# Key weights load third, the second half of x is normalised ahead of the bound, and two value products and the second bound move into step 0

**Trace summary.** The page is one execution under the profiler, slowest core; times in us unless marked ns, Lnnn a source line. Parts: engine busy times, 40 slices in busy tenths (PEclk is TensorE's granted clock), DMA queues, the critical chain, the costliest instruction groups (busy, mean ns, idle before and its releaser), DMA issues.

```text
span 162.8 us, 3901 instructions; the slowest of 8 cores (160.0 to 162.8 us)
## 1 busy us (share of the span) xinstructions
PE 141.2 (87%) x1576; PEld 93.5 (57%) x1576; DVE 85.6 (53%) x171; ACT 94.0 (58%) x170; POOL 24.3 (15%) x64
## 2 busy tenths in 40 slices
PE   6995998999889797897989889898979799999780
PEld 2453673346544454454755667674868668899530
DVE  0454622996475787877586763253536244431231
ACT  3424546465699987977876858941732941224422
POOL 7526030010010101101031010001500003000031
PEclk9999999999999999999999999999999999999955
DMA  4999999920000000000000000000000000000001
GB/s 116 230 290 251 273 343 273 280 91 0 0 4 2 4 0 4 0 4 4 0 2 4 0 4 4 0 4 0 0 2 4 0 2 4 0 0 0 4 0 64
DMA packets 6274, 9.23 MB, mean 57 GB/s; under 512 B 752, under 2 KB 5232, under 8 KB 6000
## 3 DMA queue, kind: packets, MB, share of 16 engines
q1 hardware_dynamic: 5696, 8.63, 17.9%
q10 hardware_dynamic: 560, 0.35, 1.3%
HBM read 8.71 MB, written 0.26 MB: 55 GB/s over the span
## 4 chain that ended last, share of the span: by engine, by line
PE 57%; DVE 13%; ACT 12%; DMA 7%; issue 6%; POOL 2%; SPq 1%; DVEq 0%; POOLq 0%; ACTq 0%
PE ps L384 35%; DMA wkv<-in_Wkv 7%; DVE mm L1056 7%; ACT probs L838 5%; PE ps L548 5%; PE ps L666 4%; PE ps L529 2%; PE ps L500 2%; PE ps L702 1%; PE ps L566 1%; PE ps L640 1%; ACT kst L795 1%; ACT qm L829 1%; SPq L269 1%; PE ps L692 1%
## 5 line engine op out<-in xcount | busy, mean ns | idle before, releaser
L838 ACT ACTIVATE probs<-ps,unfit 128x512 f32<-128x512 f32 x64 | 40.6, 687 | 9.6 <-PE ps L529 9.4
L1056 DVE TENSOR_REDUCE mm<-ps 128x2 f32<-128x1024 f32 x32 | 38.8, 1219 | 11.0 <-PE ps L500 10.3
L548 PE MATMUL ps<-probs,v 128*32 128x128 f32 x512 | 20.4, 278 | 2.1 <-ACT outT L844 1.8
L702 PE MATMUL ps<-ones_b 128*128 128x512 bf16 x50 | 14.9, 440 | 1.2 <-POOL ones_b L300 1.2
L384 PE MATMUL ps<-tok,wff 128*128 128x128 f32 x128 | 15.7, 277 | 0.0
L548 PEld LDWEIGHTS ps<-probs,v 128*32 128x32 f32 x512 | 12.2, 109 | 5.9 <-ACT probs L838 3.1
L384 PEld LDWEIGHTS ps<-tok,wff 128*128 128x128 f32 x128 | 15.1, 192 | 0.5 <-issue 0.2
L500 PE MATMUL ps<-kst,qst 64*128 64x512 f16 x64 | 12.1, 386 | 1.8 <-DVE mm L1056 0.5
L887 ACT ACTIVATE kst<-ps,cols 128x128 f32<-128x128 f32 x16 | 5.0, 364 | 13.6 <-PE ps L384 13.6
L529 PE MATMUL ps<-qm,kst 64*128 64x128 f16 x256 | 12.6, 217 | 0.2 <-ACT probs L838 0.2
L529 PEld LDWEIGHTS ps<-qm,kst 64*128 64x128 f16 x256 | 8.4, 94 | 4.3 <-ACT probs L838 1.2
(11 more groups left out here) (173 smaller groups left out, 232.6 us busy)
## 6 DMA issues: line engine op xcount, KB each, us to landing
wff<-in_Wff SPq DMA_DIRECT2D x1, 2048.0 KB, 16.0
x<-in_x SPq DMA_DIRECT2D x4, 256.0 KB, 6.6
wkv<-in_Wkv SPq DMA_DIRECT2D x2, 512.0 KB, 11.6
wff<-in_Wff SPq DMA_DIRECT2D x1, 1024.0 KB, 17.7
rows<-in_rows SPq DMA_DIRECT2D x1, 640.0 KB, 14.1
sel<-in_sel SPq DMA_DIRECT2D x1, 544.0 KB, 11.5
wo<-in_Wo SPq DMA_DIRECT2D x2, 256.0 KB, 10.0
wq<-in_Wq ACTq DMA_DIRECT2D x1, 256.0 KB, 9.2
```

The source lines that it names most:

```text
L548: mm_ = eng.matmul(ps[VPAD * h:VPAD * h + VPAD, PV, P * (k % 2):P * (k % 2) + P], v1[:, key, HG * G + h, :], probs[:, half, h, P * kc:P * ...
L702: eng.matmul(ps[:, bank_, :], ones_b[:, :], ones_b[:, :].unsqueeze(1).to_broadcast([P, HALF, P]), start=True, stop=True)
L838: eng.activation(probs[:, half, HP * t + q, :], ps[:, ST_BANKS[n % len(ST_BANKS)], :], ACT.Exp, scale=unfit[:, 0:1]).then_inc(exp_done, 1)
L1056: eng.tensor_reduce(mm[:, k % 2, blk, q, :], ps[:, bank(u):bank(u) + 2, :], AX.X, ALU.max).then_inc(slot_of(u), 1)
```

**Timings so far.**

| | before |
|---|---|
| median of 3 runs | 164.95 us (164.87 to 165.37) |
| the profiled execution: time, span of its slowest core | 164.66 us, 162.8 us |
| TensorE busy (matmul) | 141.2 us, 87% of the span |
| ScalarE busy | 94.0 us, 58% |
| VectorE busy | 85.6 us, 53% |
| GpSimd busy | 24.3 us, 15% |
| TensorE's share of the chain that ended last | 57% |

**Computes.**

```python
def attention(x, ctx, Wq, Wkv, Wo, bo):          # 16 heads of 16
    q = x @ Wq
    k, v = jnp.split(ctx @ Wkv, 2, axis=-1)
    out = lowmem_attention(heads(q), heads(k), heads(v))   # softmax(q k / 8) v
    return batch_to_heads(out) @ Wo + bo

def layer0(x, context):                          # x: 2 x 1024 x 256, context: 2 x 77 x 256
    x = attention(ln32(x, ln1_s, ln1_b), ln32(x, ln1_s, ln1_b), Wq1, Wkv1, Wo1, bo1) + x
    x = attention(ln32(x, ln2_s, ln2_b), context, Wq2, Wkv2, Wo2, bo2) + x
    return geglu_ff(ln32(x, ln3_s, ln3_b), Wff1, bff1, Wff2, bff2) + x

x = layer0(x, ctx_1024)
x = layer1(x, ctx_1024, ctx_1024)                # single-head attention, then an RMS norm
```

**Patch.**

- The load of Wkv1 is split in two. The key half is issued third, after the first half of x, the value half after all of x.
- The second half of x is normalised (`normed`) before the first bound (`tops`), and its turning (T1 1) and the first key product come before the query product. Two new lists, DRAINED_FIRST and DRAINS, let ScalarE and VectorE drain the second half's T1 before the first KP.
- VP 0 goes behind KS 1; VP 1 and the second `squares` go to the end of set-up. VP 2, VP 3 and `tops` 1 move from set-up and the start of step 0 into the quarters of step 0.
- The squared weights are kept in two places, so the second set can be written earlier or later without the first.
- The weighing of a half of the keys waits only for that half's value products. One less warming product runs ahead of `tops` 0, and none ahead of QP.

```diff
@@ -124,7 +124,7 @@
         ln_sq = sb("ln_sq", [P, 8])
         wide = sb("wide", [P, 2, NC, P], BF16)
 
-        w_sq = probs[:, 0, :, :].rearrange("p h n -> p (h n)").bitcast(BF16)[:, 0:4 * NC * D].rearrange("p (n c x) -> p n c x", n=2, c=NC)
+        w_sq = [t.bitcast(BF16)[:, 0:2 * NC * D].rearrange("p (c x) -> p c x", c=NC) for t in (probs[:, 0, :, :].rearrange("p h n -> p (h n)"), tok_flat)]
         ctx_sq = sb("ctx_sq", [P, NC, CTX], BF16)
         top, fit, fit_i, unfit = sb("top", [P, 5]), sb("fit", [P, 4]), sb("fit_i", [P, 4], I32), sb("unfit", [P, 2])
 
@@ -140,7 +140,7 @@
         ps = ctx.enter_context(nc.psum_tensor("ps", [P, 8, BLK], F32))
 
 
-        w_in = {n: sem(f"{n}_in") for n in ("x0", "x1", "x2", "x3", "cols", "consts", "wq1", "wkv1", "sel", "ctx", "w2", "wl1", "rows", "wo", "wff1", "wff2")}
+        w_in = {n: sem(f"{n}_in") for n in ("x0", "x1", "x2", "x3", "cols", "consts", "wq1", "wk1", "wv1", "sel", "ctx", "w2", "wl1", "rows", "wo", "wff1", "wff2")}
         pool_done = sem("pool_done")
         slot_full, slot_free = [sem(f"slot_full{i}") for i in range(4)], [sem(f"slot_free{i}") for i in range(4)]
         dve_step = sem("dve_step")
@@ -170,8 +170,10 @@
         def s_units(k, which):
             return [("S", k, u) for u in which] if k < STEPS else []
 
-        SETUP = [("T1", 0, 0), ("T1", 0, 1), ("tops", 0), ("QP",), ("normed",), ("KP", 0, 0), ("VP", 0), ("T1", 1, 0), ("T1", 1, 1), ("VP", 1), ("KP", 0, 1), ("QS", 0), ("KS", 0), ("KS", 1), ("squares", 1)]
-        SETUP += s_units(0, (0, 1)) + [("KP", 1, 0)] + s_units(0, (2, 3)) + [("KS", 2), ("KP", 1, 1), ("KS", 3)] + s_units(1, (0,)) + [("tops", 1), ("VP", 2)]
+        SETUP = [("T1", 0, 0), ("T1", 0, 1), ("normed",), ("tops", 0), ("KP", 0, 0), ("T1", 1, 0), ("T1", 1, 1), ("QP",), ("KP", 0, 1), ("QS", 0), ("KS", 0), ("KS", 1), ("VP", 0)]
+        SETUP += s_units(0, (0, 1)) + [("KP", 1, 0)] + s_units(0, (2, 3)) + [("KS", 2), ("KP", 1, 1), ("KS", 3)] + s_units(1, (0,)) + [("VP", 1), ("squares", 1)]
+
+        DRAINED_FIRST = (("T1", 1, 0), ("T1", 1, 1))
 
         LEAVING = [("QM", 0), ("QS", 1), ("KS", 4)] + s_units(1, (1,))
 
@@ -187,7 +189,7 @@
 
 
 
-        EXTRA = {(0, 0): [("VP", 3)], (0, 1): [("KS", 5)], (0, 3): [("KS", 6)], (1, 0): [("KS", 7)],
+        EXTRA = {(0, 0): [("VP", 2)], (0, 1): [("KS", 5)], (0, 2): [("tops", 1)], (0, 3): [("VP", 3), ("KS", 6)], (1, 0): [("KS", 7)],
                  (4, 3): [("TA", 0, 0)], (5, 0): [("K2P",), ("O", 0, 0)], (5, 1): [("K2S",)], (5, 3): [("ON", 0, 0), ("V2",), ("T2", 0)], (6, 0): [("Q2P", 0)], (6, 1): [("Q2S", 0, 0), ("Q2S", 0, 1)],
                  (6, 2): [("S2", 0, 0), ("S2", 0, 1)], (6, 3): [("QM2", 0, 0), ("QM2", 0, 1)], (7, 0): [("ST2", 0, 0), ("ST2", 0, 1)],
                  (7, 1): [("L1K", 1), ("PV2", 0)], (7, 2): [("TO2", 0)], (7, 3): [("TA", 0, 1), ("L1K", 0), ("O", 0, 1)]}
@@ -213,7 +215,10 @@
         SCHEDULE += [(("attended",), 0)] + [(u, 0 if u[0] in UNRINGED else 3) for u in AFTER]
 
 
-        WARM = {("tops", 0): 4, ("QP",): 1, ("TA", 1, 0): 2, ("O", 1, 0): 2, ("T2", 1): 2, ("T3", 1): 2, ("LT", 1): 2, ("LV", 1): 1}
+        WARM = {("tops", 0): 3, ("TA", 1, 0): 2, ("O", 1, 0): 2, ("T2", 1): 2, ("T3", 1): 2, ("LT", 1): 2, ("LV", 1): 1}
+
+        first_key, drains = [u for u, _ in SCHEDULE].index(("KP", 0, 0)), [u for u, _ in SCHEDULE if u not in DRAINED_FIRST]
+        DRAINS = drains[:first_key] + list(DRAINED_FIRST) + drains[first_key:]
 
         RING, held = {}, [0] * 4
         turn_of = 0
@@ -267,7 +272,9 @@
             x_v = a["x"].rearrange("(t p) d -> p t d", p=P)
             for i in range(KT // 2):
                 eng.dma_start(x[:, 2 * i:2 * i + 2, :], x_v[:, 2 * i:2 * i + 2, :]).then_inc(w_in[f"x{i}"], 16)
-            eng.dma_start(wkv1[:, :, :], chunks(a["Wkv1"])).then_inc(w_in["wkv1"], 16)
+                if i == 1:
+                    eng.dma_start(wkv1[:, :, 0:D], chunks(a["Wkv1"])[:, :, 0:D]).then_inc(w_in["wk1"], 16)
+            eng.dma_start(wkv1[:, :, D:2 * D], chunks(a["Wkv1"])[:, :, D:2 * D]).then_inc(w_in["wv1"], 16)
             eng.dma_start(sel[:, :, :], a["sel"]).then_inc(w_in["sel"], 16)
             eng.dma_start(ctxT[:, :, :], chunks(a["ctxT"])).then_inc(w_in["ctx"], 16)
             eng.dma_start(wq2[:, :, :], chunks(a["Wq2"])).then_inc(w_in["w2"], 16)
@@ -398,7 +405,7 @@
                 eng.wait_ge(w_squared, n + 1)
                 for i, w in ((0, slice(0, D)), (1, slice(D, 2 * D))):
                     lhs = wide[:, n, :, :] if (n, i) != (1, 1) else None
-                    mm_ = product(ps[:, bank(u, i), 0:D], [(ones_b[:, :] if lhs is None else lhs[:, c, :], w_sq[:, n, c, w]) for c in range(NC)])
+                    mm_ = product(ps[:, bank(u, i), 0:D], [(ones_b[:, :] if lhs is None else lhs[:, c, :], w_sq[n][:, c, w]) for c in range(NC)])
                 if n == 1:
                     mm_ = product(ps[:, bank(u, 1), D:D + CTX], [(ones_b[:, :], ctx_sq[:, c, :]) for c in range(NC)])
                 return mm_
@@ -413,13 +420,14 @@
 
             def KP(u):
                 _, o, i = u
-                eng.wait_ge(w_in["wkv1"], 16)
+                eng.wait_ge(w_in["wk1"], 16)
                 for c in range(NC):
                     emptied(eng, ("T1", i, c))
                 return product(ps[:, bank(u), :], [(wkv1[:, c, P * o:P * o + P], xT[:, c, BLK * i:BLK * i + BLK]) for c in range(NC)])
 
             def VP(u):
                 _, i = u
+                eng.wait_ge(w_in["wv1"], 16)
                 for c in range(NC):
                     emptied(eng, ("T1", i // 2, c))
                 for t in range(2):
@@ -535,10 +543,11 @@
                 G = k % GROUPS
                 if kcs[0] == 0:
                     eng.wait_ge(exp_done, st_unit(k, HG * (half + 1)))
+                if kcs[0] == 0:
+                    eng.wait_ge(pool_done, CONSTS_SET)
+                    for n in range(2 * half, 2 * half + 2):
+                        emptied(eng, ("VP", n))
                 if half == 0 and kcs[0] == 0:
-                    eng.wait_ge(pool_done, CONSTS_SET)
-                    for n in range(KT // 2):
-                        emptied(eng, ("VP", n))
                     if k >= 1:
 
                         eng.wait_ge(out_copied, k)
@@ -749,13 +758,13 @@
 
                 if n == 0:
                     eng.wait_ge(w_in["wq1"], 16)
-                    eng.wait_ge(w_in["wkv1"], 16)
+                    eng.wait_ge(w_in["wk1"], 16)
                 else:
                     eng.wait_ge(w_in["w2"], 32)
                     eng.wait_ge(w_in["ctx"], 16)
                     eng.activation(ctx_sq[:, :, :], ctxT[:, :, :], ACT.Square)
-                eng.activation(w_sq[:, n, :, 0:D], (wq1, wq2)[n][:, :, :], ACT.Square)
-                eng.activation(w_sq[:, n, :, D:2 * D], (wkv1, wkv2)[n][:, :, 0:D], ACT.Square).then_inc(w_squared, 1)
+                eng.activation(w_sq[n][:, :, 0:D], (wq1, wq2)[n][:, :, :], ACT.Square)
+                eng.activation(w_sq[n][:, :, D:2 * D], (wkv1, wkv2)[n][:, :, 0:D], ACT.Square).then_inc(w_squared, 1)
 
             def T1(u):
 
@@ -928,7 +937,7 @@
             eng.wait_ge(shift_done[0], 1)
             normed(range(2, HALF))
             squares(0)
-            for u, _ in SCHEDULE:
+            for u in DRAINS:
                 if u[0] == "squares":
                     squares(u[1])
                 elif u[0] == "normed":
```

**Predicted.** The prediction had three engines taking turns at setting the pace. From 164.95 us it took 0.5 us gained in set-up and added 1.3 us lost in step 0: about 165.7 us, range 163.5 to 167.1 us.

**Effect.** Change in run time: +1.4%.

The changed kernel took 166.55 us (median of 14 runs) against 164.72 us before (median of 14 runs). The ratio is 1.014, with a 95% interval from 1.0105 to 1.0175, so the change costs about 2.3 us; the ratio leaves out disturbed runs that the medians still contain. The forecast was 165.7 us, slower.

What follows compares the result with a forecast made beforehand.

Steps and rivals of the forecast that it cites:

- x lands later: Set-up: last quarter of x lands about 1 us later behind 256 KB more; second half's shift at about 15.9 us, not 14.92.
- The first score reduction 2.5 us earlier: Set-up: second key product starts near 20.3 us instead of 23.3 us, so score reductions start about 2.5 us earlier.
- About 0.5 us of the gain left at the end of set-up: End of set-up: second squares on ScalarE precede the first max-augmented queries, leaving about 0.5 us of the 1.7 us gain.
- 1.3 us lost in step 0 after idle time has taken its part: Step 0: added value product (1.96 us of TensorE) and bound chain (about 2.4 us on VectorE) cost 1.3 us net.
- the wait that the forecast named: Step 0: bound chain of about 2.4 us on VectorE precedes a score tile whose bank the next key selection needs.
- The way named to the other side: Step 0's idle time absorbs value product and bound almost whole; set-up's 1.7 us remain, giving 163.3 us; chance of faster 0.28.

**Why the prediction was right in sign and range, and where a step missed.**

The direction held, and the time lay inside the stated range (166.55 us measured, 163.5 to 167.1 us forecast), near its slow end. The forecast loss was 0.8 us and the measured one about 2.3 us: the term for step 0 was mis-sized by more than a factor of two. The smaller term, the gain in set-up, came out near its size for a reason other than the one given.

**The main cause.** The change moves work from set-up into step 0, the first of the eight steps: one value product more, and the second bound (`tops` 1: three small products on TensorE, then a chain of nine small VectorE operations, 2.4 us in all). Step 0 becomes 3.12 us longer by it (from 13.30 to 16.42 us between the first exponential and the first copy of a step's output, on every core to within 0.03 us), while set-up ends only 0.74 us earlier. With these moves alone, and the loads and the early order as before, the kernel took 1.2% more than before (interval 0.4 to 2.0%); with the early part alone, and step 0 as before, it took the same time (ratio 1.0002). The change as a whole costs 1.4%.

**x lands later: held.** The prediction had the second half's shift 1 us later because 256 KB more land ahead of it. The median of eight cores went from 13.71 to 14.89 us, 1.2 us later; with the loads and the early order put back and the moves kept, it was 13.74 us. The scale behind it was forecast 1.25 us later and came 1.4 us later (16.24 to 17.67 us).

**The first score reduction 2.5 us earlier: 1.8 us.** The direction held. It is not a gain of work, however. With the early part alone (key weights third, second half of x ahead of the bound, step 0 as before) the first reduction came 1.7 us earlier and the first exponential 0.57 us later, because one value product (1.96 us of TensorE) had only moved from ahead of the first reduction to behind it. On TensorE the early order brings a wait of its own: the first key product waits for an eviction that VectorE makes only after the statistics of the late x. In the changed kernel the profile shows that wait on seven of the eight cores, with 0.31 to 1.69 us; in its timeline of core 5, set-up, it is 1.34 us:

```profile
13.66 1.96 PE L391 MATMUL ps<-xT,wkv 128*128 128x512 f32 x4 [1.34 <-DVE xT L1002]
```

**About 0.5 us of the gain left at the end of set-up: 0.74 us.** The size held in part by luck. The forecast had the gain come from the early landing of the key weights, by which set-up's last TensorE products would end 1.7 us earlier. The last product for the max-augmented queries did start 1.9 us earlier (median 37.15 to 35.26 us), but with the early part alone it started 0.6 us later than before (37.72 us), and with the moves alone set-up behind the first reduction was 0.98 us shorter. So the gain came from the units that left set-up. That the second squares on ScalarE eat much of it was forecast too, and the trace shows them there. In the changed kernel's timeline (slowest core, end of set-up) TensorE's last product for the max-augmented queries starts at 35.26 us, and ScalarE, which squares until 37.04 us, copies them only from 36.94 us:

```profile
33.15 1.99 PE L391 MATMUL ps<-wkv,xT 128*128 128x256 f32 x8
...
35.26 0.22 PE L391 MATMUL ps<-sel,m_cols 128*128 128x128 f16 x1
35.68 0.32 ACT L765 ACTIVATE ctx_sq<-ctxT 128x154 bf16<-128x154 f32 x1
...
35.90 0.62 ACT L766 ACTIVATE tok<-wq 128x512 bf16<-128x512 f32 x1
...
36.42 0.62 ACT L767 ACTIVATE tok<-wkv 128x512 bf16<-128x512 f32 x1
...
36.94 0.37 ACT L838 ACTIVATE qm<-ps 128x256 f16<-128x256 f32 x1
```

With squares and bound put back into set-up, the first exponential came 0.53 us earlier than in the changed kernel, although TensorE had the bound's products to make there again.

**1.3 us lost in step 0 after idle time has taken its part: 3.12 us.** This is the step that failed. The forecast let step 0's idle time take up a good part of the value product and of the bound's chain; it took up none of either. TensorE's busy and idle time between the first exponential and the first copy of a step's output show it (medians of eight cores, us; granted clock 1.00 on every core):

| what step 0 holds | length | TensorE busy | TensorE idle |
|---|---|---|---|
| as before the change | 13.30 | 11.80 | 1.50 |
| a value product more | 15.12 | 13.62 | 1.50 |
| the bound, ahead of a score tile | 15.31 | 12.43 | 2.88 |
| the bound, behind that score tile | 14.47 | 12.59 | 1.88 |
| both, as in the changed kernel | 16.42 | 14.42 | 2.00 |

The value product alone adds 1.82 us of TensorE work, its whole time up to the start of the next product (its record of 1.96 us reaches past that), and the 1.50 us of idle time stay as they were. The bound alone adds 2.0 us: 0.63 us of work and 1.38 us of new waiting. Together they add 2.62 us of work and 0.50 us of waiting. The idle time lay elsewhere in the step. In the kernel before (core 5), the stretch into which the two units were put, from 45.75 to 51.78 us, has 0.17 us of it:

```profile
core 5: us, PE busy (x) PEld busy (x) DVE busy (x) ACT busy (x) POOL busy (x), PEclk, DMA share, GB/s
45.75:51.78 6.03, 5.86 (x92) 3.04 (x92) 3.60 (x4) 5.76 (x10) 0.00 (x0) 1.00 0.00 1
```

The timeline of the changed kernel (slowest core, step 0) shows both costs, one after the other:

```profile
46.81 0.69 DVE L1010 TENSOR_REDUCE top<-ps 128x2 f32<-128x512 f32 x1 [0.78 <-PE ps L391]
...
48.03 1.99 PE L391 MATMUL ps<-wkv,xT 128*128 128x256 f32 x8
...
49.06 0.15 DVE L1022 TENSOR_SCALAR unfit<-unfit 128x1 f32<-128x1 f32 x1
49.13 1.22 DVE L1065 TENSOR_REDUCE mm<-ps 128x2 f32<-128x1024 f32 x1
...
50.40 0.39 PE L391 MATMUL ps<-khi,sel 128*128 128x512 f16 x1 [0.38 <-DVE mm L1065]
```

The value product holds TensorE from 48.03 us to 50.02 us; the score tile's reduction waits on VectorE until the bound's last operation (49.06 us); and the next key selection starts only at 50.40 us, after 0.38 us of waiting for that reduction. So the wait that the forecast named is there; its size was missed. With the bound in step 0 and no value product behind it, TensorE waited 1.32 us for that reduction, and with the score tile reduced ahead of the bound the step fell from 15.31 to 14.47 us.

Idle time did take up a good part of a value product in another place, at the end of set-up, where TensorE waits while ScalarE squares the second weights. With one value product put back there and the bound left in step 0, the stretch from the first reduction to the first exponential grew by only 0.59 us (13.05 to 13.64; TensorE's idle time in it fell from 1.41 to 0.54 us on core 7), and step 0 became 1.11 us shorter (16.42 to 15.31).

The way named to the other side, step 0's idle time taking up the moved units almost whole, did not come about; its 163.3 us also lay just outside the range that the forecast gave.

The Trainium skill, "Perfetto Trace Analysis", section "Optimization Strategy", says that where the most contended engine changes over time, performance may be improved by interleaving the regimes. Here it did not change: before the change TensorE was the busiest engine in both stretches, for 11.31 of 11.98 us from the first reduction to the first exponential and for 11.80 of 13.30 us in step 0 (core 5), and interleaving their work lost time. The same page of the Trainium skill, section "Identifying the Most-Contended Engine", says that the share of time in which TensorE is busy with matmuls is not a good measure of how close a kernel is to its roofline. Here that share was 87% before and after, while the time rose by 1.4%, so it told nothing of the loss; how close the kernel is to a roofline no run here shows.

**What to carry to other kernels.**

Before a unit is moved from a waiting stage into a later one, measure the length of both stages between two fixed events on every core: what counts is the sum, and a product that only stands behind an event instead of ahead of it makes that event earlier and nothing faster. Ask where in the engine's order the target stage's idle time lies, and not only how much there is: step 0 had 1.50 us of it on TensorE, but 0.17 us in the stretch that got the new units, and a value product put there lengthened the step by its whole 1.82 us. A long chain of small operations should stand behind the drain that frees a buffer, not ahead of it: that one place was worth 0.84 us of 15.31 us here, and 0.14 us of 16.42 us where a value product filled the wait.

**What the runs showed of the hardware.**

Behind the first score reduction the stage lengths of a kernel, up to the last copy of a step's output, agreed over all eight cores to within 0.2 us in every kernel, although the mean granted clocks of the cores lay between 0.974 and 0.998. The cores differ by their landings: before the change ScalarE's wait for Wkv1 ended between 11.57 and 13.56 us, and the first reduction started between 27.5 and 29.5 us, both earliest on core 5 and latest on core 7.

The granted clock of core 5 differed only in the last of its stretches above: from the first output copy to the end of its span it took 108.4 us (161.2 less 52.77) where the clock was 0.96, and 107.0 us (162.9 less 55.87) where it was 0.99, with the same 1,249 matmuls. The difference lies at the end. Before the change the granted clock was 0.51 from 153 to 156 us (about the lower level, 1.2 GHz), and TensorE was busy through all 3.00 us with its last products. In the changed kernel the same products ran from 156 us on at 1.00 and kept it busy for 2.07 us. In the 3 us ahead of these stretches TensorE was busy for 1.98 us, at 1.00, in both kernels. The two stretches, columns as above:

```profile
153.00:156.00 3.00, 3.00 (x8) 1.32 (x8) 0.88 (x4) 1.09 (x5) 0.91 (x2) 0.51 0.00 0
...
156.00:159.00 3.00, 2.07 (x8) 0.92 (x8) 1.49 (x6) 1.25 (x6) 1.46 (x3) 1.00 0.00 0
```

That difference works against the one that the change makes, and is a second reason not to compare single cores by their spans.
